# Decoder layer in float32 parts: batch 0's attention heads in the slot order of batches 1 to 3, with its weight splits at the first and last stage of each group

## What was changed

Batch 0 now goes through `slots_of_group` on all engines, and its own loops are gone. Its groups don't run over: each projects its own first two heads at its head (`begins`), and its last two slots hold output products instead of projections, as in the last group of the other batches. The order of the parts of transposed probabilities becomes the same in all batches. GpSimd makes the low parts of this group's wo ahead of the first slot and of the next group's wk at the end, and in the last group those of three matrices of the experts in the last slots; ScalarE makes the high parts in like places. VectorE's search rounds and decisions are placed anew: 40 rounds and 32 decisions in batch 0, as before. At the head of batches 1 to 3 the layer's closing norm moves behind the first head's `normalise`, the exponents behind the rotations, and the sums to the second slot.

```diff
         return ()
     if b == 0:
-        return (("start", "keys", "scored0", "weighed0", "weighed1", "weighed2", "scored3", "again", "out"),
-                ("start", "keys", "scored0", "weighed1", "weighed2", "scored3", "again", "out"),
-                ("start", "keys", "scored0", "weighed1", "weighed2", "scored3", "again", "out"),
-                ("start", "keys", "scored0", "weighed0", "scored3", "again", "out"))[g]
+        return ("start", "keys", "values0", "values1", "slot1", "slot3", "out0", "out1")
     return ("values0", "slot1" if g > 0 else "slot0", "slot3", "out0", "out1", "out2")
 
 
@@ -78,9 +75,9 @@
     if b + 1 == B:
         return 0, (0,) * GH, (0,) * GH, 0
     if b == 0:
-        return 1, (1, 1, 1, 0), (1, 1, 1, 2), 1
-    return ((0, (1, 1, 0, 1), (0, 0, 0, 1), 0), (3, (1, 1, 0, 1), (0, 0, 0, 3), 0), (3, (1, 1, 0, 1), (0, 0, 0, 3), 0),
-            (3, (1, 1, 0, 1), (0, 0, 0, 4), 0))[g]
+        return 3, (1, 1, 0, 0), (0, 0, (0, 3, 3, 2)[g], 3), 0
+    return ((0, (1, 0, 0, 0), (0, 0, 0, 2), 0), (3, (1, 1, 0, 1), (0, 0, 0, 3), 0), (3, (1, 1, 0, 1), (0, 0, 0, 3), 0),
+            (3, (1, 1, 0, 1), (0, 0, 1, 4), 0))[g]
...
+
+
+def runs_over(b, g):
+
+    return b > 0 and g < NG - 1
+
+
+def begins(b, g):
+
+    return b == 0 or g == 0
...
@@ -609,28 +616,39 @@
                     root(("x1", 0))
             def slots_of_group(b, g, more):
 
-                G = b * NG + g
-                if g == 0:
-                    sines(4 * G, 0)
-                    sines(4 * G, 1)
-                    root(("out", b - 1))
-                    sines(4 * G + 1, 0)
-                    sines(4 * G + 1, 1)
-                if more:
+                G, over = b * NG + g, runs_over(b, g)
+                n0 = 4 * g + 4
+                if begins(b, g):
+                    for hh in range(2):
+                        sines(4 * G + hh, 0)
+                        sines(4 * G + hh, 1)
+                    if b > 0:
+                        root(("out", b - 1))
+                if more and (b == 0 or g > 0):
                     ev_products(4 * b + 4 + g)
+                if b == 0:
+                    weight_lo(n0 - 1)
                 for hh in range(GH):
-                    m, n = 4 * g + hh, 4 * G + hh
+                    n = 4 * G + hh
                     if hh > 0:
-                        if m + 1 < HEADS:
+                        if hh < 3 or over:
                             sines(n + 1, 1)
                         head_lo(n - 1, hh - 1)
-                    if m + 2 < HEADS:
+                    if hh < 2 or over:
                         sines(n + 2, 0)
-                    if more and hh == 1:
+                    if more and b > 0 and g == hh == 0:
+                        ev_products(4 * b + 4)
+                    if more and hh == (1 if b > 0 and g > 0 else 2):
                         sum_products(4 * b + 4 + g)
-                if g < NG - 1:
+                    if b == 0 and g == NG - 1 and hh >= 2:
+                        weight_lo(n0 + hh - 2)
+                if over:
                     sines(4 * G + 5, 1)
+                if b == 0 and g < NG - 1:
+                    weight_lo(n0 + 2, (0,))
                 head_lo(4 * G + 3, 3)
+                if b == 0:
+                    weight_lo(n0 + 2, (1,) if g < NG - 1 else range(2))
 
             root(("x2", 0))
             weight_lo(2)
...
@@ -639,37 +657,7 @@
             for b in range(B):
                 more = b + 1 < B
                 for g in range(NG):
-                    if b > 0:
-                        slots_of_group(b, g, more)
-                        continue
-                    G = b * NG + g
-                    n0 = 4 * g + 4
-
...
@@ -851,47 +839,67 @@
 
             def slots_of_group(b, g, more):
 
-                G = b * NG + g
+                G, over = b * NG + g, runs_over(b, g)
+                n0 = 4 * g + 4
                 at = counts(b, g)
 
                 def values_out(t):
                     act.wait_ge(s_V, 4 * G + 4 + t + 1)
                     nc.scalar.copy(Vg[:, t, :], ps[:, PJ + t, :]).then_inc(s_Ve, 1)
-                if g == 0:
+                if "start" in at:
+                    count(b + 1)
+                if begins(b, g):
                     for hh in range(2):
                         swapped(G, g, hh, 0)
-                        if more and hh == 0:
-                            exponentials(4 * b + 4)
                         swapped(G, g, hh, 1)
+                        if more and b == hh == 0:
+                            exponentials(4 + g)
+                        if hh == 0 and "keys" in at:
+                            count(b + 1)
+                if b == 0:
+                    weight_hi(n0 - 1)
                 values_out(0)
                 if "values0" in at:
                     count(b + 1)
                 values_out(1)
-                if more and g > 0:
+                if more and not begins(b, g):
                     exponentials(4 * b + 4 + g)
+                if "values1" in at:
+                    count(b + 1)
                 values_out(2)
                 for hh in range(GH):
-                    m, n = 4 * g + hh, 4 * G + hh
+                    n = 4 * G + hh
                     G2, g2, h2 = (G, g, hh + 2) if hh < 2 else (G + 1, g + 1, hh - 2)
                     exps(n)
                     if hh == 0:
                         values_out(3)
+                        if more and b > 0 and g == 0:
+                            exponentials(4 * b + 4)
                     else:
                         ot_out(n - 1, g, hh - 1)
                     if f"slot{hh}" in at:
                         count(b + 1)
-                    if m + 2 < HEADS:
+                    if hh < 2 or over:
                         swapped(G2, g2, h2, 0)
                     pt_out(n)
-                    if m + 2 < HEADS:
+                    if hh < 2 or over:
                         swapped(G2, g2, h2, 1)
+                    if b == 0 and g == NG - 1 and hh in (1, 2):
+                        weight_hi(n0 + hh - 1)
+                    if b == 0 and g < NG - 1 and hh == 3:
+                        weight_hi(n0 + 2)
                 if "out0" in at:
                     count(b + 1)
                 ot_out(4 * G + 3, g, 3)
+                if b == 0 and g == NG - 1:
+                    weight_hi(n0 + 2)
                 if "out1" in at:
                     count(b + 1)
...
@@ -1221,26 +1187,33 @@
 
             def slots_of_group(b, g, more):
 
-                G, k = b * NG + g, b + 1
+                G, k, over = b * NG + g, b + 1, runs_over(b, g)
                 START, BEFORE, AFTER, _ = rounds(b, g)
                 at = counts(b, g)
-                if more:
+                if "start" in at:
+                    decide(k)
+                if more and (b == 0 or g > 0):
                     exponents(4 * k + g)
-                if g == 0:
-                    for hh in range(2):
-                        rotate(G, g, hh, 0)
-                        rotate(G, g, hh, 1)
-                        if hh == 0:
-                            moments(h)
-                    normed_to(("out", b - 1), h, fo).then_inc(s_fin, 1)
+                if begins(b, g):
+                    rotate(G, g, 0, 0)
+                    rotate(G, g, 0, 1)
+                    if "keys" in at:
+                        decide(k)
+                    rotate(G, g, 1, 0)
+                    if b > 0:
+                        moments(h)
+                    rotate(G, g, 1, 1)
+                if more and b > 0 and g == 0:
+                    exponents(4 * k)
                 search(k, START)
-                if "values0" in at:
-                    decide(k)
+                for i in range(2):
+                    if f"values{i}" in at:
+                        decide(k)
                 for hh in range(GH):
-                    m, n = 4 * g + hh, 4 * G + hh
+                    n = 4 * G + hh
                     G1, g1, h1 = (G, g, hh + 1) if hh < 3 else (G + 1, g + 1, 0)
                     G2, g2, h2 = (G, g, hh + 2) if hh < 2 else (G + 1, g + 1, hh - 2)
-                    keys = hh > 0 and m + 1 < HEADS
+                    keys = 0 < hh < 3 or hh == 3 and over
                     maxima(n)
                     if keys:
                         if h1 >= 2:
@@ -1250,21 +1223,28 @@
                     normalise(n)
                     if keys:
                         rotated(G1, h1, 1)
-                    if m + 2 < HEADS:
+                    if hh < 2 or over:
                         rotate(G2, g2, h2, 0)
+                    if b > 0 and g == hh == 0:
+                        normed_to(("out", b - 1), h, fo).then_inc(s_fin, 1)
                     if f"slot{hh}" in at:
                         decide(k)
-                    if more and hh == 0:
+                    if more and hh == (1 if b > 0 and g == 0 else 0):
                         sums(4 * k + g)
```

(154 more changed lines are left out.)

3 lines of the change are left out of this document (removed).

## What the kernel has to compute

```python
def _attention(h, wq, bq, wk, bk, wv, bv, wo, bo):
    q = (h @ wq + bq).reshape(b, s, 16, 128).transpose(0, 2, 1, 3)
    k = (h @ wk + bk)...; v = (h @ wv + bv)...
    q = q * cos + _rotate_half(q) * sin
    k = k * cos + _rotate_half(k) * sin
    scores = einsum('bhqd,bhkd->bhqk', q, k) / sqrt(128)   # causal
    probs = softmax(scores)
    out = einsum('bhqk,bhkd->bhqd', probs, v)
    return out.transpose(0, 2, 1, 3).reshape(b, s, 2048) @ wo + bo
...
a = _attention(_layernorm(x, ln1_w, ln1_b), ...)
h = x + a
x = _layernorm(h + _moe(_layernorm(h, ln2_w, ln2_b), ...))
```

## The kernel as it stood

| | |
|---|---|
| median of 3 runs | 1892.65 us (1892.45 to 1892.97) |
| profiled execution | 1892.42 us, its span 1890.6 us |
| mean granted clock of TensorE | 0.979 |
| busy in the span: TensorE | 1770.7 us (94%) |
| VectorE | 1332.6 us (70%) |
| ScalarE | 975.7 us (52%) |
| GpSimd | 675.4 us (36%) |
| attention of batch 0 | about 250 to 561.7 us |
| its groups 1, 2, 3 (from the first sum into `h` of the group before) | 77.42, 76.71, 80.32 us |
| groups 1, 2, 3 of batch 1 | 68.92, 68.98, 58.96 us |

### Profiler output for the unedited kernel

One profiled execution on the slowest core, in us unless ns is written; L12 is line 12 of the kernel. 1 busy time (PEld: TensorE's weight loads), 2 busy tenths in 40 slices (PEclk: granted clock), 3 DMA queues, 4 the chain that ended last, 5 costly groups with the idle time before them and its releaser, 6 DMA issues.

```text
span 1890.6 us, 22229 instructions
## 1 busy us (share of the span) xinstructions
PE 1770.7 (94%) x7392; PEld 1285.6 (68%) x7392; DVE 1332.6 (70%) x2654; ACT 975.7 (52%) x1958; POOL 675.4 (36%) x468
## 2 busy tenths in 40 slices
PE   8997998998989999999999989999999999999798
PEld 3433465766656677777767877777767877777576
DVE  6998887878787657888886478888865364453522
ACT  5656365656754454566654456556552353463222
POOL 3677433535453514243222224324312222221122
PEclk9998999999999899999999999999999999999899
DMA  7757534254374663515254542551543634242341
GB/s 293 286 203 278 221 134 171 97 195 153 104 294 153 253 234 112 167 51 173 107 223 156 202 144 89 179 166 51 195 155 136 213 122 156 77 125 102 121 152 49
DMA packets 110706, 306.71 MB, mean 162 GB/s; under 512 B 5488, under 2 KB 79600, under 8 KB 95232
## 3 DMA queue, kind: packets, MB, share of 16 engines
q1 hardware_dynamic: 108000, 286.36, 42.8%
q10 hardware_dynamic: 2592, 18.93, 2.7%
HBM read 230.82 MB, written 74.45 MB: 161 GB/s over the span
## 4 chain that ended last, share of the span: by engine, by line
PE 56%; DVE 19%; DVEq 7%; ACT 7%; POOL 5%; issue 3%; DMA 1%; ACTq 1%; POOLq 0%; SPq 0%
PE ps L1562 12%; PE ps L1564 11%; PE ps L1563 11%; PE ps L1636 6%; PE ps L1675 5%; PE ps L1543 3%; DVEq L111 2%; PE ps L1554 2%; POOL sh L571 2%; DVE PrPT L1094 2%; DVE qk L1070 2%; DVE m L108 2%; DVE wkv L1184 2%; PE ps L1744 1%; DVE nmax L1086 1%
## 5 line engine op out<-in xcount | busy, mean ns | idle before, releaser
L571 POOL TENSOR_TENSOR sh<-sh,rope 128x512 f32<-128x512 f32 x128 | 176.3, 1378 | 452.7 <-ACT sh L815 346.1
L1562 PE MATMUL ps<-xh,w 128*128 128x512 f32 x768 | 311.4, 406 | 5.0 <-ACT rc L978 2.7
L1564 PE MATMUL ps<-xh,w 128*128 128x512 f32 x768 | 300.8, 392 | 0.0
L1563 PE MATMUL ps<-xl,w 128*128 128x512 f32 x768 | 300.2, 391 | 0.0
L824 ACT ACTIVATE PrPT<-ps,nmax 128x128 f32<-128x128 f32 (+3 forms) x256 | 132.1, 525 | 119.5 <-DVE nmax L1086 119.1
L1562 PE MATMUL ps<-w,oh 128*128 128x512 f32 x448 | 184.2, 411 | 5.9 <-POOL ol L592 3.7
L776 ACT ACTIVATE signs<-tk,cand,sgn 128x512 bf16<-128x512 f32 x186 | 150.1, 809 | 63.1 <-DVE cand L1125 47.6
L1636 PE MATMUL ps<-qk 128*128 128x128 f32 (+3 forms) x512 | 171.1, 454 | 7.8 <-DVE qk L1070 7.8
L1564 PE MATMUL ps<-w,ol 128*128 128x512 f32 x448 | 176.7, 394 | 0.0
L1563 PE MATMUL ps<-w,oh 128*128 128x512 f32 x448 | 176.5, 394 | 0.0
L1562 PEld LDWEIGHTS ps<-xh,w 128*128 128x128 f32 x768 | 144.7, 188 | 38.9 <-ACT rc L978 4.8
(11 more groups left out here) (200 smaller groups left out, 3603.6 us busy)
## 6 DMA issues: line engine op xcount, KB each, us to landing
w<-w_scratch SPq DMA_DIRECT2D x60, 2048.0 KB, 8.2
w_scratch<-w SPq DMA_DIRECT2D x18, 2048.0 KB, 10.6
w<-w_scratch SPq DMA_DIRECT2D x72, 512.0 KB, 6.9
ws<-in_wset SPq DMA_DIRECT2D x36, 512.0 KB, 6.1
kvr_scratch<-h SPq DMA_DIRECT2D x48, 256.0 KB, 6.0
w_scratch<-w ACTq DMA_DIRECT2D x6, 2048.0 KB, 12.1
wkv<-kvr_scratch SPq DMA_DIRECT2D x16, 768.0 KB, 5.1
qk<-in_wset ACTq DMA_DIRECT2D x10, 512.0 KB, 6.2
```

The costliest lines, as they stand in the source:

```text
L571: tt(sh[:, a, :], sh[:, a, :], rope[:, 1, :], ALU.mult).then_inc(s_rs, 1)
L1562: mm(dst, ah, bh, start=start, stop=False, skip_group_check=True)
L1563: mm(dst, ah, bl, start=False, stop=False, skip_group_check=True)
L1564: ins = mm(dst, al, bh, start=False, stop=stop, skip_group_check=True)
```

## On the chip

Slower: a run takes 1.4% more time than it did.

The changed kernel takes 1920.13 us (median of 4 runs, 1916.28 to 1922.37) against 1892.81 us before: ratio 1.0138, 95% interval 1.0122 to 1.0154. It is slower, by 1.4%. The profiled execution took 1916.28 us with a span of 1914.4 us, 23.8 us more than the span before.

The account below looks back on a forecast made before the run. The prediction took TensorE to set the pace in batch 0's attention: 22 us gained over four groups plus about 7 us at the heads of batches 1 to 3, 29 us in sum, giving 1863.5 us, between 1850 and 1879.

Parts of the forecast that it names:

- 2 us for VectorE: Batch 0's attention groups: 2 us added to 70.0 us because VectorE would be busy for 91%, giving 72 us a group.
- 70.0 us: Batch 0's attention groups: TensorE's length, from batch 1's last group at 58.96 us plus 48 projection matmuls, 11.0 us.
- 5.4 us a group: Batch 0's attention: gain expected from a group of 72 us, 22 us over four groups.
- The rival: Batch 0: VectorE or GpSimd late in every slot, TensorE waits about 5 us more per group, 1905 us; slower 0.08.
- 7 us expected back: Heads of batches 1 to 3: moving closing norm, exponents and sums behind the first slot returns about 7 us.
- 10.5 us of waits for rotated keys: Heads of batches 1 to 3: TensorE waits 10.5 us for rotated keys or queries, then runs slower for a while.

## Afterwards

### Why the prediction was wrong

**The main cause.** In the attention of batch 0, VectorE's serial work, not TensorE, sets the pace once the heads run in slots. With all work in place a middle group takes 81.0 us, against 76.7 us in the old order; with batch 0's 40 search rounds left out of VectorE it takes 71.7 us, against 75.2 us in the old order. Over the whole kernel those rounds cost 26 to 29 us in the new order (1920.1 against 1890.6 us by the medians, 1.38% against 0.01% over the kernel before that ran beside each) and 9 us in the old one (1892.8 against 1883.3 us).

**The step that failed: 2 us for VectorE.** The prediction took TensorE's work, 70.0 us, as the length of a group, saw that VectorE's 64 us would be 91% of it, and added 2 us. That term should have been about 9 us: 81.0 us with VectorE's work in place, 71.7 us with it relieved. The 70.0 us were a little low. They came from the last group of batch 1, taken as 58.96 us; that row stops 2.3 us before the group's first sum into `h`, to which the groups of batch 0 are measured. Measured alike it is 61.27 us and the sum 72.3 us, and 71.7 us agrees with that.

VectorE's time in group 2 shows what the 2 us left out. In the kernel before it was busy for 63.6 of 76.7 us, waited 4.9 us for TensorE's last output product and 5.0 us for replies of other engines within the group. In the changed kernel it is busy for 65.2 of 81.0 us, waits for no output product, and waits 12.4 us for replies; the rest, 3.2 and 3.5 us, is in small gaps. So the 4.9 us that it had to spare are used up, and 7.4 us of waiting for replies and 1.5 us of busy time came on top. Most of the new waiting, 5.1 us, is for ScalarE's counts: 5.4 us against 0.3 us. A decision needs a count by ScalarE, and the next count needs the decision. Once two decisions stand next to each other, and VectorE waits 1.8 us between them; twice the count stood behind ScalarE's other work, and VectorE waits 1.5 and 1.8 us. In the old order other work of VectorE stood in between. So the rise is in waits that the new order made, and their places were part of the change. That other places for the decisions would have kept the old time or gained is not shown: no run tried it.

A busy share does not give this result either. The old order's 83% was no ceiling, as 4.9 us of its idle time were spent waiting for TensorE; VectorE reaches 87 and 88% in the last groups of batch 1 of the two kernels (53.03 of 61.27 us, 55.52 of 63.30 us) and 96% in the mixer of batch 0 in the kernel before (19.1 of the 20 us from 80 us on). At 87%, 64 us of work would need 73.5 us, an estimate: that puts the gain at 3 instead of 5.4 us a group and leaves its sign.

The Trainium skill, "Perfetto Trace Analysis", section "Identifying the Most-Contended Engine", ranks Vector, Scalar and GPSIMD by occupancy and says that TensorE's matmul busy share is no good measure of how close it is to its peak, and that its headroom is judged by MFU (the matmul work done as a share of the peak) and the busy share of the weight loads. "Optimization Strategy" on the same page then looks for the gaps on the engine in question. In the changed group the trace agrees: VectorE is busy for 80% and TensorE's weight loads for 67%, though its matmuls show 88%, and it was VectorE's work whose removal shortened the group. In the old order the shares name VectorE as well (83% against 67%), but there the same removal took only 0.7 and 1.5 us off a group: the gap to look at was its wait for TensorE.

**Where the wait appears is not the cause.** In the changed kernel most of TensorE's new waiting in the middle groups is at the handovers: 5.2 to 5.6 us in each for the first sum into `h`, which stands behind a reciprocal, three rounds and two decisions on VectorE, and then seven to twelve matmuls at 0.43 us. With the three rounds put behind the sums, that wait fell to 1.3 us and the kernel took 1918.6 us, no clear gain: the rounds then stood ahead of the rotations, and TensorE waited 2.2 us for rotated keys and 3.5 us for normalised probabilities inside the next group. Eight of a middle group's eleven rounds kept their places.

**The rival was named, with too small a size.** The prediction put 8% on the kernel being slower, and its strongest way there was VectorE or GpSimd being late in every slot, TensorE waiting 5 us more a group, and 1905 us. VectorE was late, mostly at the end of a group; GpSimd's weight parts were on the path only in the last group. There its low part of one matrix, behind the sum products, held up a load, the load held up ScalarE's high part (9.4 and 3.5 us), and that stood ahead of the last head's exponentials: TensorE waited 10.1 us, and then 7.1 us for the mixer's output matrix in the same queue. With these three pieces moved the last group took 85.9 instead of 92.6 us, but the kernel 1916.2 us: 4 us less by the medians, in runs that overlap. TensorE then waited 3.9 us for the layer norm behind VectorE's late sums.

**The heads of batches 1 to 3: 7 us expected back, 5 us lost.** The 10.5 us of waits for rotated keys that the prediction gave to three heads stand at two, 5.3 us each at batches 1 and 2. They did go. In its place TensorE waits 3.5 and 2.7 us for normalised probabilities in the first group of batches 1 and 2, behind the work that was moved there, and the last groups are 2 us longer, with one more round in them. This part alone made the kernel before 0.26% slower (0.13 to 0.40%), 1898.5 us. The trace of that kernel shows these pieces, but not all of the 5 us can be put down to single waits: with one order of the heads, the stretch between the last group of batch 1 and the first mark of batch 2 took 204.0 to 207.5 us from kernel to kernel, and the stretch behind the last mark 117 to 121 us.

**What stays open.** Without the rounds the changed kernel is still 7 us slower than the kernel before without them. Up to the first mark it is 2.6 us ahead, and in groups 1 and 2 it gains 8.5 us; its last group is 6 us longer and the stretch behind it 9 us longer (222.3 against 213.5 us), and 3.5 us more are lost further on. How the 15 us split between the weight loads and the new heads was not separated; with only the new heads in the kernel before, the stretch behind the last group took 217.4 us, as before. And how much of VectorE's 9 us a group is its amount of work and how much the places of its decisions and rounds stays open.

### What to carry to other kernels

Before tightening the order around the busiest engine, take the next busiest in the stretch concerned and split its idle time by what ended it. What it waits for the busiest engine is room (here 4.9 us a group); what it waits for replies of others stays, and grows if the new order puts a request and its answer closer together (here from 5.0 to 12.4 us). To find out which engine paces a stretch, leave some of its work out in both orders and compare: here the same 40 rounds were worth 26 to 29 us in one order and 9 us in the other. A long wait that moves elsewhere when its direct cause is moved away is a sign that the engine as a whole is late, and not that one wait. And when the length of one stretch is carried over to another, both must be measured between the same events: here 2.3 us of a sum were lost that way.

### What the runs showed of the hardware

A wait costs TensorE more than its length. After idle times of 5.2 to 5.6 us at the handovers the granted clock of the middle groups was 0.96 instead of 1.00, and seven to twelve 512-column matmuls ran at 0.43 us; where the wait was 1.3 us instead, the next projections started every 0.23 us. The two windows shown without the search rounds were granted 1.00.

VectorE's busy time also holds waiting that no view of waits lists. In group 2 of the changed kernel the step that sets new candidates (128x2 values) takes 0.16 us at most places, but 0.73 us from 433.26 and 1.84 us from 483.48 us. Both times GpSimd was making a low part of weights, and both ended within 0.03 us of GpSimd's instruction (433.97 and 485.30 us). That GpSimd's instruction is the cause was not tested.
